# Four banks for the last score units, and the inverse sums sent ahead of the large loads, in a perceiver layer

**Profiler page.** The page is one execution under the profiler, slowest core; times in us unless marked ns, Lnnn a source line. Parts: engine busy times, 40 slices in busy tenths (PEclk is TensorE's granted clock), DMA queues, the critical chain, the costliest instruction groups (busy, mean ns, idle before and its releaser), DMA issues.

```text
span 2473.6 us, 48368 instructions
## 1 busy us (share of the span) xinstructions
PE 2414.1 (98%) x16506; PEld 1844.4 (75%) x16506; DVE 1811.3 (73%) x3819; ACT 1952.6 (79%) x4952; POOL 399.1 (16%) x401
## 2 busy tenths in 40 slices
PE   7999999999999999999999999999999999999897
PEld 5777777777777777777777777777777777776664
DVE  5787787777777777777777777777777777776455
ACT  4788888888888888888888888888888888888233
POOL 1121121121121121111111211211211211210000
PEclk9999999999999999999999999999999999999998
DMA  6543543443443444444444444434434434433500
GB/s 174 131 105 97 131 108 99 125 111 101 121 116 98 118 116 104 111 116 108 112 112 114 110 108 120 111 101 129 108 99 125 109 99 124 108 93 91 225 5 9
DMA packets 180890, 272.13 MB, mean 110 GB/s; under 512 B 61156, under 2 KB 94436, under 8 KB 173220
## 3 DMA queue, kind: packets, MB, share of 16 engines
q1 hardware_dynamic: 175748, 264.58, 40.6%
q10 hardware_dynamic: 4896, 4.46, 0.6%
HBM read 104.84 MB, written 9.06 MB: 46 GB/s over the span
## 4 chain that ended last, share of the span: by engine, by line
PE 84%; DVE 5%; SPq 4%; DMA 3%; issue 2%; ACT 1%; POOL 0%; POOLq 0%; DVEq 0%; ACTq 0%
PE ps_proj L1108 20%; PE ps_proj L1140 18%; PE ps_out L1221 13%; PE ps_unit L1194 13%; PE ps_tile L1179 10%; PE ps_out L1179 5%; SPq L471 4%; DMA k_stack<-k_lo 2%; DVE block_neg_max L851 1%; DVE k_hi L811 1%; DVE ctx_hi L724 1%; PE ps_proj L1272 1%; PE ps_out L1321 1%; PE ps_tile L1272 1%; DMA ctx_raw<-in_ctx 1%
## 5 line engine op out<-in xcount | busy, mean ns | idle before, releaser
L642 ACT ACTIVATE probs<-ps_unit 128x512 f32<-128x512 f32 x1568 | 937.5, 599 | 326.0 <-PE ps_unit L1194 324.4
L851 DVE TENSOR_REDUCE block_neg_max<-ps_tile 128x1 f32<-128x512 f32 x1046 | 714.8, 685 | 361.0 <-PE ps_tile L1179 348.0
L651 ACT ACTIVATE ps_tile<-ps_tile,block_neg_max 128x512 f32<-128x512 f32 x1046 | 696.0, 665 | 38.4 <-DVE block_neg_max L851 33.1
L1194 PEld LDWEIGHTS ps_unit<-q_stack,k_stack 98*128 98x128 f32 x3136 | 593.6, 191 | 135.9 <-ACT probs L642 7.0
L1194 PE MATMUL ps_unit<-q_stack,k_stack 98*128 98x256 f32 x3136 | 635.2, 284 | 3.6 <-ACT probs L642 3.6
L851 DVE TENSOR_REDUCE block_neg_max<-ps_out 128x1 f32<-128x512 f32 x522 | 357.3, 685 | 176.3 <-PE ps_out L1179 170.0
L1179 PE MATMUL ps_tile<-k_stack,q_stack 96*128 96x512 f32 x1046 | 432.1, 413 | 12.3 <-DMA k_stack<-k_lo 9.7
L1221 PE MATMUL ps_out<-probs,v_sb 128*32 128x256 f32 x6272 | 381.2, 384 | 0.8 <-ACT probs L642 0.8
L577 POOL TENSOR_TENSOR o_acc<-o_acc,alpha_cols 128x256 f32<-128x256 f32 x196 | 139.9, 734 | 1374.0 <-DMA alpha_cols<-rows 1374.0
L651 ACT ACTIVATE ps_out<-ps_out,block_neg_max 128x512 f32<-128x512 f32 x522 | 347.2, 665 | 15.7 <-DVE block_neg_max L851 13.0
L560 POOL TENSOR_TENSOR ctx_lo<-ctx_raw,ctx_hi 128x512 fp32r<-128x512 f32 x196 | 253.2, 1293 | 520.7 <-DVE ctx_hi L724 506.7
(11 more groups left out here) (189 smaller groups left out, 2271.4 us busy)
## 6 DMA issues: line engine op xcount, KB each, us to landing
k_stack<-k_hi SPq DMA_DIRECT2D x784, 128.0 KB, 2.4
ctx_raw<-in_ctx SPq DMA_DIRECT2D x49, 1024.0 KB, 6.5
k_stack<-k_lo SPq DMA_DIRECT2D x392, 128.0 KB, 2.4
alpha_cols<-rows SPq DMA_DIRECT2D x196, 128.0 KB
weight_raw<-in_w_gate_up SPq DMA_DIRECT2D x22, 256.0 KB, 4.4
turned_stats<-stats_t SPq DMA_DIRECT2D x98, 48.0 KB, 1.5
q_stack<-turned_stats SPq DMA_DIRECT2D x196, 8.0 KB, 2.0
integer_weights<-weight_int ACTq DMA_DIRECT2D x22, 128.0 KB, 6.3
```

The costliest lines, as they stand in the source:

```text
L642: nc.scalar.activation(probs[:, pair % SLOTS, s % 2, :], ps_unit[:, s % 2, :], ACT.Exp).then_inc(unit_exped, 1)
L651: nc.scalar.activation(tile_banks[tile % 3], tile_banks[tile % 3], ACT.Exp, bias=block_neg_max[:, eta, s:s + 1], accum_out=block_sum[:, et ...
L851: nc.vector.tensor_reduce(block_neg_max[:, (r - 1) % 2, s:s + 1], tile_banks[tile % 3], AX.X, ALU.max, negate=True).then_inc(tile_maxed, 1)
L1194: last = nc.tensor.matmul(ps_unit[:, s % 2, T * j:T * (j + 1)], k_stack[back // 2][0:ROWS + 2, head, P * kt:P * (kt + 1)], q_stack[0:ROWS ...
```

**Old kernel.**

| | before |
|---|---|
| median of three runs | 2477.83 us |
| profiled execution, its time | 2475.43 us |
| its span in the trace | 2473.6 us |
| mean granted TensorE clock | 0.989 |
| TensorE (PE) busy | 2414.1 us, 98% |
| ScalarE (ACT) busy | 1952.6 us, 79% |
| VectorE (DVE) busy | 1811.3 us, 73% |
| GpSimd (POOL) busy | 399.1 us, 16% |

**Task.**

```python
# cross attention: 16 heads of 32, 256 queries, 25088 keys
q = layernorm(x) @ w_q.T;  k = ctx @ w_k.T;  v = ctx @ w_v.T
attn = softmax(einsum('bqhd,bkhd->bhqk', q, k) * 32 ** -0.5)
x = x + einsum('bhqk,bkhd->bqhd', attn, v) @ w_o.T
# self attention: causal, 16 heads, latents of 64 through Wq/Wk/Wv_down, then the *_up weights, rope on half of a head
x = x + softmax(mask(q @ k.T / sqrt(32))) @ v @ Wc
# feed-forward, integers in -128..127 for weights and activations
h = fake_quant(silu(xq @ gate.T) * (xq @ up.T))
x = x + h @ fake_quant(w_down).T
```

**Modification.** Units of the last two rounds use four banks in turn, two of `ps_unit` and two of `ps_proj`, and wait for the exponential four units back instead of two. The output matmuls of these rounds come two units later (after units 11 and 3 instead of 9 and 1). The inverse sums are written by four DMAs straight from `stats_t` into the layout in which they are read, instead of by one DMA into a scratch tensor and a second one that reorders it; these four stand ahead of the load of `wo`. The load of the up weights, `up_q`, moves from ahead of them to behind the spreading of the inverse sums.

```diff
--- before.py
+++ after.py
@@ -207,6 +207,10 @@
         turn_banks = [ps_tile[:, i, :].bitcast(BF16) for i in range(2)]
 
         tile_banks = [ps_tile[:, 0, :], ps_tile[:, 1, :], ps_out[:, 1, :]]
+
+        def unit_bank(h, s):
+
+            return (ps_proj if h > HALVES and s % 4 >= 2 else ps_unit)[:, s % 2, :]
 
         tokens_landed = sem("tokens_landed")
         wq_landed = sem("wq_landed")
@@ -495,23 +499,19 @@
                         spread_row(rows_dram, 2 * eta + a, alpha_landed[eta])
 
             halves(sync, half)
-            load_integers(1, up_q)
-
-
+
+            sync.wait_ge(sums_inverted, 1)
+            for b in range(4):
+                sync.dma_start(
+                    bass.AP(tensor=inverse_dram.tensor, offset=32 * b, ap=[[P, 2 * STEPS], [1, 32]]),
+                    stats_t[32 * b:32 * (b + 1), 0:32]).then_inc(inverse_stored, 16)
             sync.wait_ge(v_projected, 2 * HALVES)
             sync.dma_start(wo_sb[:], wo).then_inc(wo_landed, 16)
-
-            sync.wait_ge(sums_inverted, 1)
-            sync.dma_start(turned_dram[:, 0:32], stats_t[:, 0:32]).then_inc(turned_stored, 16)
-            sync.wait_ge(turned_stored, 16 * (HALVES + 1))
-            sync.dma_start(
-                inverse_dram[:], bass.AP(tensor=turned_dram.tensor, offset=0,
-                                         ap=[[96, 2 * STEPS], [96 * 32, 4], [1, 32]]),
-            ).then_inc(inverse_stored, 16)
-            sync.wait_ge(inverse_stored, 16)
+            sync.wait_ge(inverse_stored, 16 * 4)
             sync.wait_ge(out_scaled, 2 * HALVES)
             for chunk in range(C):
                 spread_row(inverse_dram, chunk, inverse_landed)
+            load_integers(1, up_q)
 
             for i in range(4):
                 for late in range(2):
@@ -639,7 +639,7 @@
                         act.wait_ge(unit_scored, unit + 1)
 
                         need(act, pair_used, pair - SLOTS + 1)
-                        nc.scalar.activation(probs[:, pair % SLOTS, s % 2, :], ps_unit[:, s % 2, :],
+                        nc.scalar.activation(probs[:, pair % SLOTS, s % 2, :], unit_bank(h, s),
                                              ACT.Exp).then_inc(unit_exped, 1)
                     if in_range(h, 1, HALVES):
                         tile = STEPS * (h - 1) + s
@@ -1187,11 +1187,18 @@
                             pe.wait_ge(rows_landed[(r - 3) % 2], 32 * (2 * m + (r - 3) // 2 + 1))
                             if isinstance(h, int) and h == 3:
                                 pe.wait_ge(ones_landed, 32)
-                        need(pe, unit_exped, unit - 1)
+                        if h <= HALVES:
+                            need(pe, unit_exped, unit - 1)
+                        elif h == HALVES + 1 and s < 2:
+                            pe.wait_ge(unit_exped, unit - 1)
+                        elif h == HALVES + 1 and s < 4:
+                            pe.wait_ge(v_made, 2 * HALVES)
+                        else:
+                            pe.wait_ge(unit_exped, unit - 3)
                         a, kt, jp = s // 8, s % 8 // 2, s % 2
                         for j in range(2):
                             head = HP * (back % 2) + HG * a + 2 * jp + j
-                            last = nc.tensor.matmul(ps_unit[:, s % 2, T * j:T * (j + 1)],
+                            last = nc.tensor.matmul(unit_bank(h, s)[:, T * j:T * (j + 1)],
                                                     k_stack[back // 2][0:ROWS + 2, head, P * kt:P * (kt + 1)],
                                                     q_stack[0:ROWS + 2, head, :], start=True, stop=True)
                         last.then_inc(unit_scored, 1)
@@ -1203,9 +1210,9 @@
                             v_piece(h - 1, (r - 1) % 4, m + (r - 1) // 4, s // 2, False)
                     elif s >= 8 and in_range(h, 1, HALVES - 1):
                         v_piece(h - 1, (r - 1) % 4, m + (r - 1) // 4, s - 8, True)
-                    if s == 9 and in_range(h, 3, LAST):
+                    if s == (9 if h <= HALVES else 11) and in_range(h, 3, LAST):
                         output(h - 3, 0)
-                    if s == 1 and in_range(h, 4, LAST):
+                    if s == (1 if h <= HALVES else 3) and in_range(h, 4, LAST):
                         output(h - 4, 1)
 
             def output(half_done, a):
```

**Effect.** Run time stayed within half a per cent, down by 0.26%.

The changed kernel takes 2472.14 us, the median of 16 runs (2469.36 to 2476.81); sixteen runs of the kernel before in the same sessions have a median of 2480.27 us. The ratio is 0.9974 with a 95% interval of 0.9967 to 0.9981, so the change saves 6.4 us (4.7 to 8.2). The two medians by themselves are 8.1 us apart, at the upper end of that interval.

The account below looks back on a forecast made before the run. The prediction took TensorE's stops for exponentials and the late inverse sums as the limits of the last two rounds. It summed 2.9 + 1.1 = 4.0 us, plus 0.5 us for the clock: 2477.8 - 4.5 = 2473.3 us, range 2470.0 to 2477.0 us.

Parts of the forecast that it names:

- Some 2.9 us go: TensorE's waits for exponentials in the last two rounds: four banks remove some 2.9 of 3.6 us, keeping 0.7 us at the head.
- The clock, put at 0.5 us: TensorE behind the shortened stops: less time at the low clock, an estimated gain of 0.5 us.
- land several microseconds ahead of need: Inverse sums issued in front of the large loads arrive early, so VectorE's wait of 1.1 us for them goes.
- It can't give more, because the last output then ends last.: Gain from earlier inverse sums is capped at 1.1 us, since TensorE's last output then ends last.
- The order of the queue: The inverse sums' first hop takes 9.12 us because it queues behind the loads of the up weights and `wo`.
- The tail gets no new wait.: After the last rounds: up weights have about 20 us of room and self-attention weights are issued earlier, so no added wait.
- The way to the other side: Kept first waits and a delayed, colliding `wo` load hold up the projection, or full probability slots stop ScalarE: 2478.5 us.

**Why the total held and its parts did not.**

**Main cause.** The end of the cross attention is the later of two chains, counted here from the first unit of the last two rounds. TensorE's last output ended after 32.1 us and the multiplication had to wait for the DMA spread of the inverse sums until 33.6 us. The change moves both by 6.6 us, to 25.5 and 27.0 us. That is why it saves 6.4 us (4.7 to 8.2), and why its halves do not: with the four banks and later outputs alone, TensorE finished at 26.6 us, VectorE waited 7.32 us for the spread, and the kernel was 1.0 us above before (interval from 1.5 below to 3.2 above); with the DMA order and single hop alone it was 2.7 us faster (0.5 to 4.7), and in its trace the multiplication came 1.0 us earlier and the `wo` projection, behind a shorter stop, took 1.7 us less.

**The time was right, the sum was not.** The prediction was 2473.3 us, 4.5 us below before, in a range of 2470.0 to 2477.0 us. Measured were 2472.14 us and 6.4 us; the 4.5 us lie just below the measured interval of 4.7 to 8.2 us.

- *"Some 2.9 us go" from TensorE's stops.* Mis-sized: the last two rounds shrank by 6.6 us. The waits at the head of the first round stayed whole (0.75 and 0.59 us, 1.3 us where 0.7 us had been kept), and the one ahead of the last output grew from 0.78 to 1.29 us, so TensorE's idle time fell only from 3.6 to 1.9 us. The other 4.9 us went from time shown as busy. The second of the rounds ran at full clock in both traces and shrank from 15.6 us (2290.11 to 2305.74) to 13.5 us (2291.41 to 2304.87); its idle time fell by only 0.5 us. The rest is matmuls closer together: four unit matmuls took 1.00 us where the weights of the second pair were loaded only after a wait of 0.20 us for an exponential, and 0.72 us in a row. Over both rounds such waits ahead of the units' weight loads fell from 15 (5.5 us) to 6 (2.2 us).
- *The clock, put at 0.5 us.* Not settled. In the first round the granted clock was 0.79 before and 0.86 after, and that round shrank by 4.4 us, from 16.43 to 12.00 us. But three more kernels with the same TensorE instructions as the changed one ran it at other clocks: 0.74 (13.15 us) with the whole DMA part put back, 1.00 (11.11 us) with only the load of the up weights put back in front, and 0.74 (13.02 us) with the two hops put back. Even at 0.74, below the 0.79 of before, the round was 3.3 us shorter. So some 1.1 us of the 6.6 us at most is the clock, an estimate from these traces, and they don't show that it comes from the change. The second round took 13.5 us in all four.
- *The inverse sums "land several microseconds ahead of need", and the wait of 1.1 us goes.* Wrong. They landed 6.6 us earlier, but need moved by as much, and 1.03 us of waiting stayed. Two things in the trace before pointed to it: the buffer they are spread into is still used by GpSimd's last scaling, done 16.3 us after the first unit of the last rounds, and the spread took 9.2 us from first issue to landing, which makes 25.5 us at the earliest. In the trace after they were 16.9 and 10.0 us.
- *"It can't give more, because the last output then ends last."* This is the step that hid the gain. It compared the old landing with the old end of TensorE; with TensorE 5.5 us faster the old landing would have cost 7.32 us, as the run with only the four banks and the later outputs shows. The parts were summed, where the later of two chains had to be taken after both had moved.
- *The order of the queue.* Right: the first hop took 9.12 us behind the loads of the up weights and of `wo`. With only the up weights put back in front of the changed kernel's small writes, the last of these took 5.85 us, the sums landed 3.0 us later, and the gain was 4.2 us (2.2 to 6.5). With the order kept and two hops again, they landed 1.3 us later. The Trainium skill, page "DMA: Bandwidth & Descriptors", section "Two DMAs through the same engine are not ordered", says that descriptors in one queue of a DMA engine start in order; the trace before agrees, as the first hop landed at 2295.3 us, 0.2 us after the load of `wo` issued ahead of it (2284.72 us, 10.4 us to landing).
- *"The tail gets no new wait."* Wrong. The self-attention weights were indeed issued earlier, and the last of them was there 46.6 us after the first unit of the last two rounds (48.8 us before). But the input of the latents was ready at 44.9 us instead of 51.9 us, so the latent matmuls now wait 1.7 us for the weights (from 2324.36 to 2326.05 us). The load of the up weights, moved behind the spread, now stands between it and these weights; with that load back in front they were there at 45.1 us, though the spread came 3.0 us later. In the changed kernel with the outputs put back in their old place the projection took 1.7 us less, and the latents still began only 0.5 us earlier, after 2.6 us of this wait.
- *The way to the other side* did not come: `wo` landed 5.0 us after its issue, long before it was needed, and ScalarE was never stopped by full probability slots.

Too small a gain from the units, a missed limit and a missed new wait partly cancelled each other, so the sum came out near the time. That nearness is luck: neither of the two main terms, 2.9 and 1.1 us, came out as sized.

**What to carry to other kernels.**

When two chains meet, write down both arrival times, apply the change to both, and take the later; a wait of 1 us between them says how little one of them alone can bring, not how much both can. After every move in a DMA queue, ask what the load that was moved back now stands in front of. A stop between short matmuls can cost more than the idle time shown for it (here 1.00 us of busy time for four matmuls instead of 0.72 us), so look at the waits of the weight loads too.

**What the runs showed of the hardware.**

The `wo` projection, 16 matmuls, took longer the longer TensorE had stopped ahead of it: 7.13 us after a stop of 1.86 us (in two kernels, granted clock 1.00), 8.83 us after 2.79, 2.81 or 3.09 us (0.80 to 0.81 where read), and 10.10 and 10.16 us after 6.67 and 9.08 us (about 0.7). The levels are 2.4 and 1.2 GHz, and shares between them are stretches with part of each: in the changed kernel the projection had 0.61 from 2307.66 to 2312.00 us and 1.00 from there on. So a stop shortened by 0.95 us gave 1.7 us more behind it, which is most of the gain of the DMA part alone. The Trainium skill, page "TensorE: Matmul & The Clock Gate", section "HAM oscillation — how this bites in real kernels", says that TensorE falls back to the low clock when it waits for DMA between groups of matmuls; this case's traces agree for the stops of 2.79 us and more ahead of the projection, and show no low clock behind the two of 1.86 us. Inside the first of the last two rounds the stops don't foretell it: behind the same two stops (0.74 to 0.75 us, and 0.52 to 0.59 us) the round had a granted clock of 1.00, 0.86, 0.74 and 0.74 in four kernels with the same TensorE instructions.

The spread of 512 KB in four DMAs took 9.2 to 10.9 us from first issue to landing in the five traces where VectorE waited for it, while the tail's large loads moved some 400 GB/s. The Trainium skill, page "DMA: Bandwidth & Descriptors", section "Why a DMA increments its semaphore by 16 and not by 1", says that a DMA runs on the largest number of engines, up to 16, that divides the outermost dimension of both its sides; that dimension is 4 in the source of this spread. The trace before agrees: from 2300 to 2302 us, with the spread in flight and the loads behind it barely begun, the mean busy share of the 16 DMA engines was 0.25, as four busy engines give, at 69 to 80 GB/s. No run here changes the source's shape, so how much of the 9.2 to 10.9 us comes from it is not shown.
